# Another order of work on five engines from the first attention to the first experts

## The edit

Only the order of calls, some waits, one PSUM bank and the number of idle products change; but for the idle products and one copy cut in two, the arithmetic is the same.

- ScalarE: the copy of ones into `Kaug` is cut in two, one for each batch, behind the key copies. `z_split` copies the high part first, and the whole one after `z_low`. The load of the Silu table stands ahead of the first `z_split`; the exponential of the temperature stands between the batches.
- TensorE: `v_proj` (now in bank 0) goes between the first batch's maxima, in the place of idle products. After the second batch's scores come 8 idle products, the turned tokens and the first two expert units, then router, two units, and the last value products. In the expert stream `out_proj(1)` moves from unit 1 to 4, and what follows it by 3 units each.
- VectorE: `normalise(0)` goes ahead of `max_parts(1)`; the second layer's weights and context norms go behind `normalise(1)`.
- GpSimd: the root of the first batch goes ahead of the other roots and of expert weights 4 to 7; the last two experts' weights go behind the root of the second batch.

```diff
@@ GpSimd
+            inverse_root(1, 0)
+            pool.wait_ge(z_ok[0], 2)
+            for e in range(NST, E - 2):
+                split_weights(e)
             pool.wait_ge(c_ss, 1)
...
             pool.wait_ge(sim_rn, 1)
-            split_weights(NST)
-            inverse_root(1, 0)
-            pool.wait_ge(z_ok[0], 2)
-            for e in range(NST + 1, E):
-                split_weights(e)
-            inverse_root(1, 1)
...
+            inverse_root(1, 1)
+            for e in range(E - 2, E):
+                split_weights(e)
@@ ScalarE
             def z_split(b, bank):
                 act.wait_ge(zt_ps[b], 2)
+                copy(Zhi[:, tokens(b)], PS[:, bank, :]).then_inc(z_hi, 1)
+                act.wait_ge(zsplit_ok, b + 1)
                 copy(ZT[:, tokens(b)], PS[:, bank, :]).then_inc(zt_ok[b], 1)
-                copy(Zhi[:, tokens(b)], PS[:, bank, :]).then_inc(z_hi, 1)
-            act.wait_ge(ld_c0, 16)
-            copy(Kaug[96:P, :, :, :].rearrange("p b g n -> p (b g) n"),
-                 C0s[96:P, C0["ones"]].unsqueeze(1).broadcast_to([32, B * G0, GH * KC])).then_inc(kones, 1)
+            def key_ones(b):
+                act.wait_ge(ld_c0, 16)
+                copy(Kaug[96:P, b, :, :], C0s[96:P, C0["ones"]].unsqueeze(1).broadcast_to([32, G0, GH * KC])).then_inc(kones, 1)
             k_high(0)
             k_high(1)
             zt_copy(0, 0, 0)
             for g in range(G0):
                 q_high(0, g)
+            key_ones(0)
             zt_copy(0, 1, 0)
...
             for u in range(UH):
                 exps(0, u)
+                if u == 2:
+                    key_ones(1)
+            act.wait_ge(t_min, 1)
+            nc.scalar.activation(tscale[:, :], tscale[:, :], ACT.Exp).then_inc(t_exp, 1)
             m_rows(1)
             for u in range(UH):
                 exps(1, u)
-                if u == 0:
-                    act.wait_ge(t_min, 1)
-                    nc.scalar.activation(tscale[:, :], tscale[:, :], ACT.Exp).then_inc(t_exp, 1)
+            nc.scalar.preload_act_table(ACT.Silu)
             z_split(0, 4)
-            nc.scalar.preload_act_table(ACT.Silu)
...
-                if u == 7:
+                if u == 11:
                     act.wait_ge(mn_ps, 1)
...
-                if u == 14:
+                if u == 16:
                     z_split(1, 4)
-                if u == 17:
+                if u == 20:
                     half_tanh(1)
@@ VectorE
             for n in range(8):
                 nat_first(n)
+                if n == 3:
+                    v_blocks(0)
             max_parts(0)
             m_rows(0)
-            v_blocks(0)
             v_blocks(1)
+            temperature()
             for n in range(16):
                 nat_second(n)
+            normalise(0)
             max_parts(1)
             m_rows(1)
-            weights_second()
-            normalise(0)
             dve.wait_ge(proj_ps, 1)
             add_to_x(0, 5)
             norm_stats(1, 0)
-            context_norms()
             norm_apply(1, 0)
             z_low(0, 4)
...
             normalise(1)
-            context_rows()
+            context_norms()
+            weights_second()
             dve.wait_ge(proj_ps, 2)
             add_to_x(1, 6)
             norm_stats(1, 1)
             weigh(0)
             gated(0)
             norm_apply(1, 1)
-            prepare_keys()
+            context_rows()
             gated(1)
             z_low(1, 4)
+            prepare_keys()
...
             gated(2)
-            weigh(1)
             mask_rows()
             key_blocks()
             key_parts()
+            gated(3)
+            weigh(1)
             directions()
-            for n in range(3, E):
+            for n in range(4, E):
                 gated(n)
@@ TensorE
             def scores(b, u):
                 if n == 0:
                     pe.wait_ge(q_ok[1], G0)
-                    pe.wait_ge(kones, 1)
+                    pe.wait_ge(v_ok, 2)
+                if u == 0:
+                    pe.wait_ge(kones, b + 1)
...
-            idle_turns(3, 5)
+            idle_turns(2, 5)
             transposes(0, 1, 0)
-            idle_turns(3, 5)
             nat_first(0)
+            nat_first(1)
             q_proj(1, 0)
-            nat_first(1)
-            idle_turns(2, 0)
             nat_first(2)
+            v_proj(0)
+            nat_first(3)
             q_proj(1, 1)
-            nat_first(3)
-            idle_turns(2, 0)
             nat_first(4)
             q_proj(1, 2)
             nat_first(5)
-            idle_turns(2, 0)
+            v_proj(1)
             nat_first(6)
             q_proj(1, 3)
             nat_first(7)
-            idle_turns(4, 0)
             max_rows(0)
-            for b in range(B):
-                v_proj(b)
             scores(0, 0)
...
             scores(1, 4)
             values(1, 1)
             scores(1, 5)
+            pe.wait_ge(x_ok[0], 1)
+            idle_turns(8, 5)
             transposes(1, 0, 4)
-            values(1, 2)
-            pe.wait_ge(x_ok[0], 1)
-            router(0, 5)
...
                 if u % UB == 0:
-                    pe.wait_ge(zsplit_ok, b + 1)
+                    pe.wait_ge(z_hi, b + 1)
...
                 nc.tensor.matmul(to, lo, Zhi[:, tokens(b)], start=False, stop=False)
+                if u % UB == 0:
+                    pe.wait_ge(zsplit_ok, b + 1)
                 nc.tensor.matmul(to, hi, Zlo[:, tokens(b)], start=False, stop=True).then_inc(h_ps, 1)
...
             pe.wait_ge(exp_ok, 2 * UH)
-            for u in range(LAG):
-                up(u)
+            up(0)
+            up(1)
+            router(0, 5)
+            up(2)
+            up(3)
+            values(1, 2)
             pe.wait_ge(ld_down, 32)
             for u in range(UB):
                 down(u)
                 up(u + LAG)
-                if u == 1:
+                if u == 4:
                     out_proj(1, 6)
-                if u == 3:
+                if u == 7:
                     turned_context()
-                if u == 6:
+                if u == 9:
                     context_keys()
-                if u == 8:
+                if u == 11:
                     transposes(1, 1, 4)
-                if u == 12:
+                if u == 15:
                     router(1, 7)
```

More of the change, by code:

```diff
@@ L465, in v_blocks @@
                 dve.wait_ge(v_ps, b + 1)
-                nc.vector.tensor_tensor(V2[:, b, :, :, :], PS[0:BK, 6 + b, 0:NB * D].rearrange("p (j g v) -> p j g v", j=NB, g=G0),
+                nc.vector.tensor_tensor(V2[:, b, :, :, :], PS[0:BK, 0, 0:NB * D].rearrange("p (j g v) -> p j g v", j=NB, g=G0),
                                         C0s[0:BK, C0["vmask"]].rearrange("p (j v) -> p j v", j=NB).unsqueeze(2).broadcast_to([BK, NB, G0, VS]), ALU.mult).then_inc(v_ok, 1)
@@ L511, in z_low @@
                 dve.wait_ge(z_hi, b + 1)
-                dve.wait_ge(zt_ok[b], 2)
                 nc.vector.tensor_tensor(Zlo[:, tokens(b)], PS[:, bank, :], Zhi[:, tokens(b)].bitcast(fp32),
@@ L521, in context_norms, with temperature @@
                 nc.vector.tensor_scalar(cstat[:, :], cstat[:, :], 1.0 / D, 1e-6, ALU.mult, ALU.add).then_inc(c_ss, 1)
+            def temperature():
+                dve.wait_ge(ld_w1, 16)
+                nc.vector.tensor_scalar_min(tscale[:, :], W1s[:, W1["temp"]], CLAMP).then_inc(t_min, 1)
             def weights_second():
@@ L528, in weights_second @@
                 nc.vector.tensor_scalar_max(sims[:, :], sims[:, :], 1e-24).then_inc(sim_ss, 1)
-                nc.vector.tensor_scalar_min(tscale[:, :], W1s[:, W1["temp"]], CLAMP).then_inc(t_min, 1)
                 link(nc.vector.tensor_scalar_add(W1s[:, W1["rms"]], W1s[:, W1["rms"]], 1.0))
@@ L855, in v_proj @@
                 if b == 0:
+                    pe.wait_ge(zt_ok[1], 1)
                     pe.wait_ge(ld_wvo, 16)
                     pe.wait_ge(ld_ctx4, 16)
+                else:
+                    pe.wait_ge(v_ok, 1)
                 for j in range(NB):
-                    last = nc.tensor.matmul(PS[0:BK, 6 + b, j * D:(j + 1) * D], ctx4[:, b, KB[j]:KB[j] + BK], W0s[:, W0["v"]],
+                    last = nc.tensor.matmul(PS[0:BK, 0, j * D:(j + 1) * D], ctx4[:, b, KB[j]:KB[j] + BK], W0s[:, W0["v"]],
                                             start=True, stop=True)
@@ L882, in values @@
                 pe.wait_ge(exp_ok, n + 2)
[L883 to L886, removed]
+                if j == 0 and b:
+                    pe.wait_ge(ont_ok, b)
                 for bank in (6, 7):
@@ L968, in _ @@
             nat_second(3)
-            nat_second(4)
             values(0, 0)
             scores(0, 3)
+            nat_second(4)
             nat_second(5)
+            scores(0, 4)
             nat_second(6)
             nat_second(7)
-            scores(0, 4)
+            values(0, 1)
+            scores(0, 5)
             nat_second(8)
             nat_second(9)
-            values(0, 1)
```

(7 more changed lines are left out.)

## The computation

```python
x = x + xattn0(layernorm(x), ctx, ctx)           # 16 heads of 8, 77 context rows per batch
x = x + experts(layernorm(x))                     # 8 experts of 512, top 2, silu
x = x + xattn1(layernorm(x), ctx, mask)           # 4 heads of 32, rope, RMS norm of ctx
x = x + low_rank(layernorm(x))                    # base product and top-1 of 4 low-rank parts
```

## The kernel as it stood

| | before |
|---|---|
| time, median of 2 runs | 248.4 us (248.29 to 248.51) |
| the profiled execution | 246.02 us |
| its span in the profile | 244.2 us |
| TensorE busy (matmul) | 217.7 us, 89% |
| VectorE busy | 118.8 us, 49% |
| ScalarE busy | 84.4 us, 35% |
| GpSimd busy | 43.4 us, 18% |
| mean granted TensorE clock | 0.955 |

### One profiled run, no edit

One profiled execution on the slowest core, in us unless ns is written; L12 is line 12 of the kernel. 1 busy time (PEld: TensorE's weight loads), 2 busy tenths in 40 slices (PEclk: granted clock), 3 DMA queues, 4 the chain that ended last, 5 costly groups with the idle time before them and its releaser, 6 DMA issues.

```text
span 244.2 us, 3318 instructions
## 1 busy us (share of the span) xinstructions
PE 217.7 (89%) x1283; PEld 166.0 (68%) x1283; DVE 118.8 (49%) x352; ACT 84.4 (35%) x132; POOL 43.4 (18%) x44
## 2 busy tenths in 40 slices
PE   7689989569497999999999999999899879995993
PEld 6546633232156999999999787995799665754782
DVE  3397754664258721781115255110954734626371
ACT  2535553441442335333333331872144002230000
POOL 2126792004770100000001000000010700000120
PEclk9999999957889999999999999999999979997998
DMA  6992032000000000000000000000000010000001
GB/s 176 388 405 87 1 89 86 0 3 0 0 0 0 4 0 0 3 1 0 3 0 0 3 0 0 3 0 0 3 0 1 4 44 0 0 0 3 0 0 43
DMA packets 4954, 8.24 MB, mean 34 GB/s; under 512 B 381, under 2 KB 3146, under 8 KB 4682
## 3 DMA queue, kind: packets, MB, share of 16 engines
q1 hardware_dynamic: 4362, 7.32, 8.4%
q10 hardware_dynamic: 576, 0.71, 1.1%
HBM read 7.50 MB, written 0.52 MB: 33 GB/s over the span
## 4 chain that ended last, share of the span: by engine, by line
PE 61%; DVE 10%; ACT 1%; issue 1%
PE PS L1022 22%; PE PS L1094 7%; PE PS L1011 5%; PE PS L1012 5%; PE PS L1013 5%; DVE PTs L676 3%; PE PS L1057 2%; PE PS L1029 2%; PE PS L1050 1%; PE PS L890 1%; DVE rsum L507 1%; PE PS L801 1%; PE PS L1064 1%; PE PS L1044 1%; PE PS L1040 1%; PE PS L1089 1%
## 5 line engine op out<-in xcount | busy, mean ns | idle before, releaser
L1022 PEld LDWEIGHTS PS<-W2s,H 128*128 128x128 f32 x512 | 65.4, 191 | 6.8 <-ACT H L343 1.7
L1022 PE MATMUL PS<-W2s,H 128*128 128x128 f32 x512 | 67.6, 276 | 0.0
L343 ACT ACTIVATE H<-PS 128x512 f32<-128x512 f32 x64 | 38.1, 598 | 72.9 <-PE PS L1013 72.7
L204 POOL TENSOR_TENSOR rstd<-ve,mhalf 128x4 f32<-128x4 f32 x8 | 8.1, 1012 | 148.1 <-DVE ve L438 148.0
L651 DVE SCALAR_TENSOR_TENSOR X<-PS,gate,X 128x128 f32<-128x128 f32 x64 | 18.0, 343 | 30.5 <-PE PS L1022 30.4
L1011 PE MATMUL PS<-Zhi,W1hi 128*128 128x512 f32 x64 | 30.3, 473 | 0.0
L1094 PE MATMUL PS<-W1hi,identr 128*128 128x512 f32 x98 | 28.3, 431 | 0.0
L1013 PE MATMUL PS<-Zlo,W1hi 128*128 128x512 f32 x64 | 25.2, 394 | 0.0
L1012 PE MATMUL PS<-Zhi,W1lo 128*128 128x512 f32 x64 | 25.2, 394 | 0.0
L1094 PEld LDWEIGHTS PS<-W1hi,identr 128*128 128x128 f32 x98 | 18.8, 203 | 4.9 <-issue 1.5
L306 ACT ACTIVATE PTs<-PS 103x1024 f32<-103x1024 f32 x12 | 12.1, 1023 | 15.2 <-PE PS L875 15.0
(11 more groups left out here) (164 smaller groups left out, 277.1 us busy)
## 6 DMA issues: line engine op xcount, KB each, us to landing
Wst<-up SPq DMA_DIRECT2D x8, 256.0 KB, 5.4
W2s<-down SPq DMA_DIRECT2D x2, 1024.0 KB, 11.5
C1s<-c SPq DMA_DIRECT2D x1, 749.0 KB, 8.0
W1s<-w SPq DMA_DIRECT2D x1, 572.5 KB, 9.3
X<-x SPq DMA_DIRECT2D x2, 256.0 KB, 4.9
out<-X SPq DMA_DIRECT2D x2, 256.0 KB, 2.3
C0s<-c ACTq DMA_DIRECT2D x1, 356.0 KB, 6.4
ctx<-ctx SPq DMA_DIRECT2D x1, 308.0 KB, 6.7
```

Of the source, the lines that this page charges most:

```text
L343: nc.scalar.activation(H[:, u % NH, :], PS[:, u % 2, :], ACT.Silu).then_inc(silu_ok, 1)
L1022: last = nc.tensor.matmul(PS[:, 2 + n % 2, t * P:(t + 1) * P], H[:, u % NH, t * P:(t + 1) * P], W2s[:, e, c, :], start=(c == 0 and t == 0) ...
```

## Forecast, written ahead of the run

TensorE was taken to set the pace from the first expert product on, so its start and later interruptions count. Terms -1.7 (front included), -1.8 and +0.3 sum to -3.2, giving 245.2 us, range 241.8 to 248.0.

## Measured

New time over old: 1.0336, so slower.

| | before | after |
|---|---|---|
| time, median | 248.4 us (10 runs, 244.75 to 250.03) | 255.53 us (11 runs, 254.09 to 256.71) |
| ratio to before | | 1.0336, 95% interval 1.0282 to 1.0389 |
| span of the profiled execution | 244.2 us | 254.1 us |
| TensorE busy (matmul) | 217.7 us, 89% | 221.4 us, 87% |
| mean granted TensorE clock | 0.955 | 0.919 |

The kernel became slower by 3.4%. Ratios and their intervals leave out single runs in a slower state, over 1.5% above the kernel's fastest.

A forecast was written before the change was run, and what follows sets the result against it.

The forecast's parts named there:

- The front: Before the first scores: moving the halved ones copy frees about 2 us, waiting for both value blocks takes about 1 back: -1.0.
- The middle: First normalisation to first expert product: out-projection near 53.4 us, expert product near 65; -1.7 us in all, front included.
- The low clock: Around the second batch's maxima: TensorE idles some 4 us, so the low clock is expected there again (0.58 granted before).
- The strongest way to the other side: Second batch's maxima: their 4 us delay stays whole, the low clock stretches later products, time ends near 250 us.
- The second out-projection: In the expert stream: three units later it should no longer wait for a reciprocal, some 1.8 us of stall: -1.8.
- New waits for context rows and GpSimd: Last term, after the second out-projection: new waits there cost about +0.3 us.

## Afterwards

### Why the prediction was wrong

The main cause of the slowdown: two new waits of TensorE for VectorE in the expert stream, 4.17 and 4.07 us, and the low clock behind each, 2.7 and 2.2 us. They are 13.1 us together, against 2.6 us by which the expert stream starts earlier and a wait of 1.66 us that the change took away. With the two orders that make them put right and all else of the change left in, the kernel took 244.63 us against 255.53 with the change as it was and 248.32 before.

- The front, where a copy of ones was halved and moved behind the key copies: forecast -1.0 us. The first scores started 2.05 us earlier (27.16 against 29.21). The forecast counted their wait for the value blocks, 2.14 us in the profile, but not the clock behind it: the first four score products took 2.01 us against 1.19, the granted clock was 0.78 from 20 to 30 us (1.00 before), and the last row-maximum product of the first attention ended only 0.5 us earlier (43.28 against 43.79). The direction was right; how near the size came depends on where it is read.
- The middle: the first expert product was forecast near 65 us and started at 64.48; the gain up to the first `down` was 2.6 us, forecast 1.7. The low clock came back there as forecast (0.69 granted from 50 to 60 us). The first normalisation, 4 us ahead of the second batch's maxima, was forecast to put the first out-projection at 53.4 us, 0.5 later; it started at 54.46, 1.6 later. From there to the first expert product it took 10.0 us and not the 11.6 that the two forecasts imply, so part of the hit at 65 us is two misses that cancel. The strongest way to the other side was that this delay stays whole and the time ends near 250 us; it was not what happened, as the expert stream started earlier.
- The second out-projection: forecast -1.8 us for its wait. It now follows the unit before it at once; the old wait was 1.66 us. Right by itself.
- The step that failed is the last term, "New waits for context rows and GpSimd: about +0.3", a size given without a reason. It measured 8.2 us of waits and 4.9 us of low clock behind them, 13.1 in all. The forecast counted what the out-projection gains from moving three units later, and did not follow the others that moved with it to whoever needs them; the router is not in the term at all. The router, three units later, stands right ahead of the fifth expert's first `down`; on VectorE the expert choice (2.77 us) and then the third sum (1.13 us), which frees that product's bank, come behind the router. Their durations stood in the trace of before, where they took as long and had three units of time. With only the pieces between the units moved in the kernel before, and the three ScalarE pieces that go with them, it took 253.1 us (median of three runs; a fourth took 258.21), and the same wait of 4.07 us came. With the change and the third sum put ahead of the choice, that wait was gone and the kernel took 248.42 us.
- The other half was the wait that the term names, and its size was wrong. GpSimd's splits of the last two experts' weights, moved behind the second batch's root, run beside the four row normalisations that the same root releases. These took 4.36 us instead of 1.11, and the context rows, moved behind them, made TensorE wait 4.17 us. With the splits put back ahead of the root and nothing else undone the four took 1.11 us, the wait 0.92, and the kernel 249.34 us.
- The low clock was forecast for the middle alone. The forecast did not ask whether a new wait in the stream would bring it there too: behind both waits of over 4 us the products ran at half speed (`down` 1.79 us against 0.89).

Put right one at a time, the two gave 6.2 us (the splits) and 7.1 us (the sum); together 10.9, which is 2.4 less than their sum. The profiles show where: from the first `down` to the last expert sum it took 129.7 us with the change, 123.6 with the splits put back, 125.1 with the sum put ahead, 119.2 with both and 118.5 before, so there the two gave 6.1 and 4.6 us and together 10.5. The rest lies in front and behind: what follows the last sum took 54.0, 54.1, 49.9, 52.8 and 52.7 us, with a granted clock of 0.88 to 0.97. Nothing here shows that either order makes that difference; the runs of one kernel spread by 1 to 5 us, and one run lay further off (258.21).

### What to carry to other kernels

When work moves later in one engine's stream, follow each moved piece to the first reader of its result and to all that stands behind that reader on its own in-order engine. Here a sum that needed nothing of the router stood behind it, and moving the sum ahead of the choice took the wait away. Before work is put on GpSimd beside a short VectorE chain that another engine waits for, look at what VectorE does in that time: a row that is "busy" for four times its usual length can be a wait in disguise, as here, where it went back to 1.11 us when the GpSimd work was moved away. And count a wait of some 4 us of TensorE at more than its length: here each cost over half as much again in the products behind it. Waits of 0.9 and 1.2 us left the granted clock at 1.00, but behind the 2.14 us ahead of the first scores, with a wait of 1.38 us just before it, the products ran at half speed too.

### What the runs showed of the hardware

GpSimd's splits held VectorE up, and were not held up themselves. A row normalisation (128x128, tensor and results in SBUF) took 340 ns with GpSimd idle and up to 1419 ns beside its weight splits; the four of them ended with the last split. The splits took 1.04 and 1.26 us beside them, and 1.04 and 1.27 us in the kernel before with VectorE idle (at 60.18 and 61.30 us there). The expert sum just ahead, which reads PSUM, took its usual 1.13 us although a split began inside it. The Trainium skill, "SBUF — State Buffer", section "Who interferes with whom", gives the rule: VectorE's tensor-by-scalar operations in a two-port mode need the port pair that GpSimd uses, and "whoever issues first gets the shared pair for the whole instruction; the other fully blocks". VectorE's durations agree, 1.11 us against 4.36; that it is a port lock no run here can show. The same section of the Trainium skill also says that an operation of VectorE with two SBUF inputs contends with a GpSimd operation that reads SBUF. The timeline of the kernel before shows this in small, where the first batch's choice ran beside the last split:

```profile
71.00 1.34 POOL L213 TENSOR_TENSOR W1lo<-Wst,W1hi 128x512 fp32r<-128x512 f32 x1
...
71.45 0.94 DVE L629 TENSOR_TENSOR pick<-tie,tiem 128x32 f32<-128x32 f32 x1
...
73.62 0.19 DVE L629 TENSOR_TENSOR pick<-tie,tiem 128x32 f32<-128x32 f32 x1
```

The same operation took 0.94 us beside GpSimd's split and 0.19 us two microseconds later without it. In the kernel before, this row cost 0.75 us; in the kernel after, four longer operations met four splits on the way to TensorE's next product, and cost 3.25.

TensorE's clock was at its lower level behind both waits of over 4 us in the expert stream: `down` took 1.79 us, then 0.89, the ratio of the two levels (1.2 and 2.4 GHz). The Trainium skill, "TensorE: Matmul & The Clock Gate", section "What's actually happening", says that "the default state is throttled, and activity releases the throttle"; the rows agree: granted 1.00 from 64 to 84 us, 0.66 on average from 84 to 94 us with the wait in it, and 1.00 again from 94 to 106 us.
